# Third layer's edge stage over 79 tiles in the given order, with logits written by index

**Profile.** One profiled execution on the slowest core, in us unless ns is written; L12 is line 12 of the kernel. 1 busy time (PEld: TensorE's weight loads), 2 busy tenths in 40 slices (PEclk: granted clock), 3 DMA queues, 4 the chain that ended last, 5 costly groups with the idle time before them and its releaser, 6 DMA issues. The chain is left out here.

```text
span 2631.8 us, 39619 instructions
## 1 busy us (share of the span) xinstructions
PE 1987.8 (76%) x7874; PEld 1191.0 (45%) x7875; DVE 1423.0 (54%) x3379; ACT 831.4 (32%) x2050; POOL 882.6 (34%) x989
## 2 busy tenths in 40 slices
PE   5570089596698798976579999999996697634683
PEld 2220033253354443443258888888885353322341
DVE  5764477364200466851267777777775473310554
ACT  0210034200210102641167777777774002101000
POOL 0287065174000465620043333333330000066571
PEclk9795599798799899988789999999998798855796
DMA  1110365265200475633144444444441650010462
GB/s 51 58 40 7 104 190 172 70 181 159 114 0 3 146 207 154 197 77 128 61 140 139 140 142 137 138 142 142 142 141 52 225 187 0 32 25 6 126 173 72
DMA packets 137100, 290.92 MB, mean 111 GB/s; under 512 B 43594, under 2 KB 51376, under 8 KB 136397
## 3 DMA queue, kind: packets, MB, share of 16 engines
q0 software_dynamic: 60352, 183.84, 24.9%
q1 hardware_dynamic: 73644, 102.70, 12.0%
q10 hardware_dynamic: 3040, 3.65, 0.5%
HBM read 249.82 MB, written 40.20 MB: 110 GB/s over the span
## 5 line engine op out<-in xcount | busy, mean ns | idle before, releaser
L1018 PE MATMUL psum<-gb,oh 128*128 128x512 f32 x504 | 286.3, 659 | 0.0
L713 POOL COPY idx<-srcI 128x6 int32 (+1 forms) x84 | 20.8, 248 | 756.0 <-POOLq L221 319.2
L1541 ACT ACTIVATE units<-psum,bkvc,gkvc 128x128 f32<-128x128 f32 x672 | 239.6, 445 | 0.8 <-PE psum L1495 0.8
L1428 POOL DMA_INDIRECT qg<-d_tq,idx x84 | 79.3, 945 | 347.9 <-DVE lg L1601 346.6
L720 POOL DMA_INDIRECT gb<-d_ts,idx x168 | 159.8, 951 | 66.8 <-issue 40.2
L995 DVE TENSOR_TENSOR gb<-gb,wt 128x512 f32<-128x512 f32 x252 | 172.6, 685 | 0.1
L1297 PE MATMUL psum<-msgs,marks 128*128 128x512 f32 x336 | 167.7, 623 | 5.1 <-DVE msgs L1258 4.1
L993 DVE TENSOR_SCALAR oh<-lane,dloc 128x128 f32<-128x128 f32 x252 | 74.8, 297 | 175.8 <-PE psum L1018 71.5
L1015 PEld LDWEIGHTS psum<-wt,oh 128*128 128x128 f32 x504 | 93.3, 197 | 135.2 <-issue 133.9
L1533 ACT ACTIVATE hid<-hid,nb,rs 128x512 f32<-128x512 f32 x168 | 128.0, 809 | 53.1 <-DVE nb L1580 53.1
L1214 ACT ACTIVATE msgs<-t,srt 128x128 f32<-128x128 f32 x252 | 78.2, 388 | 200.1 <-DVE t L1242 192.7
(11 more groups left out here) (323 smaller groups left out, 4372.5 us busy)
## 6 DMA issues: line engine op xcount, KB each, us to landing
d_vd<-vout SPq DMA_DIRECT2D x84, 256.0 KB, 2.5
gb<-d_vd SPq DMA_DIRECT2D x21, 1024.0 KB, 5.5
W<-in_L_gnn_W SPq DMA_DIRECT2D x2, 4096.0 KB, 19.9
spread<-d_dlocd SPq DMA_DIRECT2D x6, 896.0 KB, 4.2
h3r<-d_h3d SPq DMA_DIRECT2D x84, 64.0 KB, 3.3
Wqkv<-in_L_gnn_Wqkv SPq DMA_DIRECT2D x1, 3072.0 KB
d_h3d<-h SPq DMA_DIRECT2D x21, 128.0 KB
gb<-d_ts,idx POOLq DMA_INDIRECT x168, 4.0
```

The source lines that it names most:

```text
L1018: pe.matmul(e.acc[:, bass.ds(blk * D, D)], e.oh[:, u, :], e.gb2[:, u, :], start=False, stop=True, skip_group_check=True).then_inc(used, 1)
L1541: i = a.activation(e.units[:, (4 * k + c) * P:(4 * k + c + 1) * P], e.ps[3 + k][:, c * P:(c + 1) * P], ACT.Relu, scale=e.gkvc[:, 4 * k + c ...
```

**Starting point.**

| what | before |
|---|---|
| device time, median of 3 | 2634.0 us |
| span of the profiled execution | 2631.8 us |
| TensorE busy | 1987.8 us (76%) |
| VectorE busy | 1423.0 us (54%) |
| ScalarE busy | 831.4 us (32%) |
| GpSimd busy | 882.6 us (34%) |
| third layer's edge stage | about 1322 to 2022 us |

**Computes.**

```python
def _mlp(x, W1, b1, g, be, W2, b2):
    hdn = x @ W1 + b1
    hdn = _ln(hdn) * g + be
    hdn = jax.nn.relu(hdn)
    return hdn @ W2 + b2
src, dst = (edge_index[0], edge_index[1])
kv_in = jnp.concatenate([h[src], edge_feat], axis=-1)      # edge_feat: 10000 x 128
k = _mlp(kv_in, hk_W1, hk_b1, hk_g, hk_be, hk_W2, hk_b2).reshape(-1, NH, HEAD)   # 16 heads of 32
v = _mlp(kv_in, hv_W1, hv_b1, hv_g, hv_be, hv_W2, hv_b2).reshape(-1, NH, HEAD)
q = _mlp(h, hq_W1, hq_b1, hq_g, hq_be, hq_W2, hq_b2).reshape(-1, NH, HEAD)
logits = jnp.sum(q[dst] * k, axis=-1) / np.float32(np.sqrt(HEAD))
mx = jax.ops.segment_max(logits, dst, num_segments=N)
ex = jnp.exp(logits - mx[dst])
den = jax.ops.segment_sum(ex, dst, num_segments=N)
alpha = ex / den[dst]
m = alpha[..., None] * v
out = jax.ops.segment_sum(m, dst, num_segments=N).reshape(N, OUT)
```

**Patch.** The edge stage of the third layer walks the 10000 edges in their given order, 79 tiles (`ET`), in place of 84 tiles of slots. The attributes are then a plain load, issued by SyncE. Source, destination and slot of each edge in the given order are brought into three tables ahead of the first layer. The logits are no longer turned on TensorE, but written by GpSimd with an index to a table in memory (`lgd`), which the feed-forward stage of the first layer fills with zeros; the softmax reads them and turns their layout with a copy on VectorE. The value rows lie by edge number, and the weighted sums fetch them by index (`idI`). All loops that fetch rows are written out without the copies of index columns. The ring of value rows has four places in place of two.

```diff
@@ scatter_records
+                g.tensor_copy(e.slotall[:, bass.ds(it * SC, SC)], e.slotbuf[:, half, :]).then_inc(kept, 1)
@@ load_sorted
+        @block.gpsimd
+        def _(g):
+            g.memset(e.ordI[:, 0:2, :], 0).then_inc(given, 1)
+            g.iota(e.ordI[:, 2, :], pattern=[[1, P]], base=SLOTS, channel_multiplier=0).then_inc(given, 1)
+            g.wait_ge(ranked, 16 * 6)
+            g.tensor_copy(e.ordF[:, :, :], e.ordI[:, :, :]).then_inc(widened, 1)
...
+            a.dma_start(e.slotd.rearrange("(p c) a -> p (c a)", c=EC), e.slotall[:, :]).then_inc(slotted, 16)
...
+            for k, tile in enumerate((e.osrc, e.odst, e.oslot)):
+                a.activation(tile[:, :], e.ps[3][:, k * ET:(k + 1) * ET], ACT.Copy).then_inc(ordered, 1)
@@ segment_softmax
+            if by_slot:
+                st(v.tensor_copy(A3, e.segB[:, 0:W].rearrange("p (j h) -> p h j", h=H)))
+                st.settle()
...
+            if by_slot:
+                sp.dma_start(e.segB[:, 0:W], e.lgd[0:SLOTS, :].rearrange("(p j) h -> p (j h)", p=P)).then_inc(io, 16)
+            else:
+                sp.dma_start(A3, e.rowd[0:H, 0:SLOTS].rearrange("h (p j) -> p h j", p=P)).then_inc(io, 16)
@@ gather_loop
+def gather_loop(g, e, name, index, table, buf, free, got, ring=RING, K=1):
+
+    for t in range(NT):
+        if t >= ring:
+            g.wait_ge(free, (t + 1 - ring) * K)
+        g.indirect_dma_start(buf[:, t % ring, :], None, table[:, :],
+                             bass.IndirectOffsetOnAxis(ap=index[:, t:t + 1], axis=0)).then_inc(got[t % ring], 16)
@@ weighted_sums: always gathers, in this layer with table e.vd and index e.idI
-                    sp.dma_start(e.gb0[:, r * U:(r + 1) * U, :],
-                                 e.vd[bass.ds(it * (U * P), U * P), :].rearrange("(u p) n -> p u n", p=P)).then_inc(got[r], 16)
+            gather_loop(g, e, name, index, table, e.gb0, msg, got.sems)
@@ ffn
+        @block.sync
+        def _(sp):
+            sp.dma_start(e.lgd[0:SLOTS, :].rearrange("(p j) h -> p j h", p=P),
+                         e.zeros[:, None, 0:16].to_broadcast([P, SEG, 16])).then_inc(blank, 16)
+            sp.wait_ge(blank, 16)
@@ l2_edges, GpSimd
+            for s in range(-5, ET + 2):
+                t = s + 5
+                if t < ET:
+                    if t >= U:
+                        g.wait_ge(added, t + 1 - U)
+                    fetch(got[0], e.gkv, e.tkv, e.osrc, t)
+                t = s + 2
+                if 0 <= t < ET:
+                    if t >= U:
+                        g.wait_ge(lgr, (t + 1 - U) * PR)
+                    fetch(got[1], e.qg, e.tq2, e.odst, t)
+                t = s - 1
+                if 0 <= t < ET:
+                    g.wait_ge(lgr, (t + 1) * PR)
+                    put(lst, e.lgd, e.lg[:, t % U, 0:H], t)
@@ l2_edges, SyncE
-                    hold(sp, (vo, it * U + (u + 1)))
-                    sp.dma_start(e.vd[bass.ds((it * U + u) * P, P), :], e.vout[:, u % 2, :]).then_inc(vst[u % 2], 16)
-                    hold(sp, (rc, it * U + (u + 1)))
-                    sp.dma_start(e.rowd[0:H, bass.ds((it * U + u) * P, P)], e.rowb[0:H, u * P:(u + 1) * P]).then_inc(rst[u], 16)
+            def store(t):
+                sp.wait_ge(vo, t + 1)
+                sp.dma_start(e.vd[t * P:(t + 1) * P, :], e.vout[:, t % U, :]).then_inc(vst[t % U], 16)
+
+            for t in range(ET):
+                n = min(P, EDGES - t * P)
+                if t >= U:
+                    sp.wait_ge(ta, t + 1 - U)
+                sp.dma_start(e.ea[0:n, t % U, :], e.attributes[t * P:t * P + n, :]).then_inc(egot[t % U], 16)
+                if t >= U:
+                    store(t - U)
@@ l2_edges, TensorE
-            steps(pe, [(1, hidden), (4, attributes), (0, keys), (3, first), (0, values), (-1, row)])
+            steps(pe, [(1, hidden), (4, attributes), (0, keys), (3, first), (0, values)])
@@ l2_edges, ScalarE
-            steps(a, [(1, units), (4, turned_in), (2, root), (2, normalize), (0, value_out), (-1, row_out)])
+            steps(a, [(1, units), (4, turned_in), (2, root), (2, normalize), (0, value_out)])
```

More of the change, by code:

```diff
@@ L20 @@
 NT = EDGES // P + 1 + NB
+ET = -(-EDGES // P)
 U = 4
@@ L464, in scatter_records @@
     nc = e.nc
-    rank, slots, staged = e.sem("rank"), e.sem("rec_slots"), e.sem("rec_staged")
+    rank, slots, staged, kept = e.sem("rank"), e.sem("rec_slots"), e.sem("rec_staged"), e.sem("rec_kept")
     written = [e.landed() + e.landed() for half in range(2)]
@@ L506, in turn @@
                                            accum_out=e.slotb[:, j:j + 1]).then_inc(rank, 1)
-                hold(v, (rank, it * (2 * SC) + 2 * SC), *[(sem, k * 16) for sem in written[half]])
+                hold(v, (rank, it * (2 * SC) + 2 * SC), (kept, it - 1), *[(sem, k * 16) for sem in written[half]])
                 v.tensor_tensor(e.slotbuf[:, half, :], e.slota[:, :], e.slotb[:, :], ALU.add).then_inc(slots, 1)
@@ L525, in _ @@
                     g.wait_ge(sem, 16 * (EC // SC // 2))
+            g.wait_ge(kept, EC // SC)
 def load_sorted(e):
@@ L537, in load_sorted, with _ @@
     sv, emb = e.sem("srt_steps"), e.sem("srt_row")
+    given, slotted, ranked = e.sem("ord_given"), e.sem("ord_slotted"), e.sem("ord_ranked")
+    widened, across, ordered = e.sem("ord_widened"), e.sem("ord_across"), e.sem("ord_done")
+    full = EDGES // P
     with nc.Block() as block:
+        @block.gpsimd
[4 more added lines that the diff above has]
+            g.tensor_copy(e.ordF[:, :, :], e.ordI[:, :, :]).then_inc(widened, 1)
+        @block.scalar
+        def _(a):
+            a.dma_start(e.slotd.rearrange("(p c) a -> p (c a)", c=EC), e.slotall[:, :]).then_inc(slotted, 16)
+            a.wait_ge(given, 2)
+            a.wait_ge(slotted, 16)
+            for k, src in enumerate((e.src_in, e.dst_in, e.slotd.rearrange("n a -> (n a)"))):
+                a.dma_start(e.ordI[0:full, k, :], src[0:full * P].rearrange("(t p) -> t p", p=P)).then_inc(ranked, 16)
+                a.dma_start(e.ordI[full:ET, k, 0:EDGES - full * P], line(src[full * P:EDGES])).then_inc(ranked, 16)
+            a.wait_ge(across, 1)
+            for k, tile in enumerate((e.osrc, e.odst, e.oslot)):
+                a.activation(tile[:, :], e.ps[3][:, k * ET:(k + 1) * ET], ACT.Copy).then_inc(ordered, 1)
+            a.wait_ge(ordered, 3)
         @block.sync
@@ L560, in _ @@
             pe.transpose(e.ps[0][0:NT, 0:P], e.srt[:, :, F_DST], e.ident[:, :]).then_inc(dt, 1)
-            pe.wait_ge(sv, 6)
+            pe.wait_ge(sv, 5)
             pe.transpose(e.ps[2][0:NT, 0:P], e.dloc[:, :], e.ident[:, :]).then_inc(local, 1)
@@ L567, in _ @@
             i.then_inc(emb, 1)
+            pe.wait_ge(widened, 1)
+            for k in range(3):
+                i = pe.transpose(e.ps[3][:, k * ET:(k + 1) * ET], e.ordF[:, k, :], e.ident[0:ET, 0:ET])
+            i.then_inc(across, 1)
         @block.vector
@@ L576, in _ @@
             st(v.tensor_copy(e.srcI[:, :], e.srt[:, :, F_SRC]))
-            st(v.tensor_copy(e.dstI[:, :], e.srt[:, :, F_DST]))
             st(v.tensor_copy(e.idI[:, :], e.srt[:, :, F_ID]))
@@ L616, in _, with segment_softmax @@
                                 ALU.is_equal).then_inc(read, 1)
-def segment_softmax(e, name, H, floor_zero):
+def segment_softmax(e, name, H, floor_zero, by_slot=False):
     nc = e.nc
@@ L694, in _ @@
         def _(sp):
-            sp.dma_start(A3, e.rowd[0:H, 0:SLOTS].rearrange("h (p j) -> p h j", p=P)).then_inc(io, 16)
+            if by_slot:
+                sp.dma_start(e.segB[:, 0:W], e.lgd[0:SLOTS, :].rearrange("(p j) h -> p (j h)", p=P)).then_inc(io, 16)
+            else:
+                sp.dma_start(A3, e.rowd[0:H, 0:SLOTS].rearrange("h (p j) -> p h j", p=P)).then_inc(io, 16)
             sp.wait_ge(ex, 2)
@@ L798, in _ @@
         def _(g):
-            gather_loop(g, e, "a0", [(e.srcI, e.tq, e.gb0)], multiplied, [got.sems])
+            gather_loop(g, e, "a0", e.srcI, e.tq, e.gb0, multiplied, got.sems)
         @block.vector
@@ L944, in sync, with weighted_sums @@
             sp.dma_start(e.h3d[:, bass.ds(t * (U * P), U * P)], e.h3[0:64, :]).then_inc(self.stored, 16)
-def weighted_sums(e, name, H, table, prefetch=()):
+def weighted_sums(e, name, H, table, index, prefetch=()):
     DH = D // H
     nc = e.nc
-    got = RingRows(e) if table is not None else [e.sem(f"{name}_got{r}") for r in range(RT)]
+    got = RingRows(e)
     used, rowin, wts = e.sem(f"{name}_used"), e.sem(f"{name}_rowin"), e.sem(f"{name}_weights")
@@ L956, in weighted_sums, with _ @@
     with nc.Block() as block:
[L957 to L965, removed]
-                    sp.dma_start(e.gb0[:, r * U:(r + 1) * U, :],
-                                 e.vd[bass.ds(it * (U * P), U * P), :].rearrange("(u p) n -> p u n", p=P)).then_inc(got[r], 16)
[L969 to L972, removed]
+        @block.gpsimd
+        def _(g):
+            gather_loop(g, e, name, index, table, e.gb0, msg, got.sems)
```

(96 more changed lines are left out.)

**Effect.** New time over old: 1.164, so slower.

The changed kernel takes 3070.0 us (median of 4 runs, 3058.87 to 3072.25) against 2635.3 us for the kernel before in the same rounds. The ratio is 1.164, 95% interval 1.161 to 1.168. The forecast was 2815 us with a range of 2750 to 2890: the right side, but 435 us lost where 181 were expected.

What follows compares the result with a forecast made beforehand. The prediction took a per-tile chain through SyncE's store and attribute load to bound the third layer's edge stage: 79 x 11.4 + 20 = 920 us against 700, +220 us, with about -35 us elsewhere, giving 2815 us, range 2750 to 2890.

Steps and rivals of the forecast that it cites:

- the ring: Third layer's edge stage: value matmuls, copy, store, attribute load and its landing follow one another every tile, about 11.4 us.
- the landing of the load: Third layer's edge stage: the 64 KB attribute load behind the store was taken to land, with wake-up, in 2.8 us.
- The clock: Third layer's edge stage: matmuls were taken at 7.35 us a tile; no term for a lower clock was given.
- The sum: Third layer's edge stage: 79 tiles x 11.4 us + 20 us = 920 us, against 700 before, +220 us.
- The fewer tiles: Third layer's edge stage: 5 tiles fewer at 8.1 us each save 40 us.
- the dropped transpose: Third layer's edge stage: no transpose of the logits, about 0.24 us in each of 79 tiles, saves 19 us.
- The written-out fetches: Row-fetching loops without index copies: 12.1 us of waits in last layer's logits, perhaps 8 us in each of two sums.
- The strongest way to the other side: Third layer's edge stage: loads come early enough, 60 us and 35 us are saved, about 2545 us; faster had chance 0.12.

**Why the side was right and the size wrong.**

The main cause of the slowdown is one line of SyncE's order. The load of a tile's attributes was issued only behind the store of value rows that had just been computed, and TensorE wanted the attributes about one microsecond after it had finished those value rows. With that order alone changed, so that each load is issued four tiles ahead of its use, the kernel took 2563.6 us in place of 3070.0, and 2.8% less than the kernel before. TensorE's waits for attributes fell from 377.5 us to the one at the start of the stage (30.4 us), which the kernel before has too. The edge stage lost 507 us against that kernel (1160 against 653 us from its first load on). TensorE's idle time makes 344 of them, and 163 are its own matmuls, the same 3081, slower because the granted clock fell behind the waits (0.84 over the stage against 0.99).

Two steps of the prediction failed, both in the size of the ring: the landing of the load was taken too short, and the matmuls behind the wait were priced at full clock. The second was the larger.

- **The ring of waits: right.** The prediction read from the order of the loop that values, copy, store, load and turn of the attributes close a ring, so that every tile pays the landing of a load. In the trace after, 75 of 79 tiles wait for it, and SyncE issues the load right behind the store each time. The wait was 4.7 us a tile; the forecast's 11.4 us a tile with 7.9 us of TensorE work (8.1 less the dropped 0.24) left 3.5.
- **The landing of the load: mis-sized.** The sum took 2.8 us, from a load of the same shape (3.3 us) and a store (2.5 us) of the kernel before. It measured 4.3 us. What failed was to look at the load and the store only, and to take less than the 3.3 us that the row of the same shape had. GpSimd's fetches of 512 and 264 KB are released at the same point of the loop: in the tile shown they start 1.8 and 0.5 us ahead of the load. With these fetches held until the load had landed, and nothing else changed, it took 2.1 us and the kernel 2824.0 us. It took 2.1 us as well in the kernel with the early loads, where the fetches start 1.2 us or more behind it. With the load issued ahead of the store but still with the fetches it took 3.3 us and the kernel 2943.9 us. The Trainium skill, page "DMA: Bandwidth & Descriptors", section "Issuing engines are not separate DMA queues", says that DMAs started by the scalar, sync or gpsimd engine run on the same 16 DMA engines and interleave. The runs agree with this as far as they go: 2.1 against 4.3 us for the same load, set by what another engine had started. At a mean DMA share of 0.25 the stage looked empty; in the 5 us of the wait the share was 0.74.
- **The clock: left out.** The prediction kept the matmuls of the ring at 7.35 us a tile, their length at full clock. After an idle 5 us in the tile shown, TensorE's granted clock was 0.50, its lower level, for the next 5.5 us, and the key matmuls came 0.43 us apart in place of 0.23. A tile's TensorE work without the wait took 14.94 - 4.71 = 10.23 us, where the kernel with the early loads had 7.97: 2.3 us a tile (an estimate from these times). With 20 matmuls without a use put into each wait the clock stayed at 1.00 and the kernel took 2957.3 us, 113 us less, although the added matmuls lengthened the start of the stage and at times ran past the landing. The Trainium skill, page "TensorE: Matmul & The Clock Gate", section "Loop structure matters more than you think", shows a loop that waits for a DMA ahead of its matmuls as the one whose clock falls to half. The trace agrees, with 0.50 behind the wait and 0.84 over the stage.
- **The sum.** The prediction had 11.4 us a tile. From the first load behind a store to the last, the measured tile is (2433.72 - 1343.26) / 73 = 14.9 us. Of the 3.5 us between them the clock makes 2.3 and the longer wait 4.7 - 3.5 = 1.2. The landing was 1.5 us longer than taken, and the small rest of the ring (the copy, SyncE's issues, and how much of it the transposes cover) came out 0.3 us shorter. On 73 tiles the 3.5 us are 258 us. The start and the end of the stage took about 18 us less than the sum gave them, so that the stage missed by 240 (1160 us from the first load on, 920 forecast), and the work outside it by 13: nearly all of the 255 us that the forecast missed.
- **The fewer tiles: right; the dropped transpose: priced too high.** The prediction had 40 + 19 = 59 us. Once the loads came in time the edge stage was 720.1 - 673.8 = 46 us shorter. From store to store a tile then took 7.97 us, against 8.05 before (means from 1400 to 1850 us), so that the dropped transpose gave back 0.08 us a tile, or about 6 us, a third of what it was priced at.
- **The written-out fetches: right in the sums, less in all.** Forecast were 8 us in each of the two sums that fetched already. From first to last large sum matmul the first layer's went from 118.4 to 109.9 us, the last layer's from 121.6 to 109.8 us, and the last layer's logits gained 10.5 us. But the third layer's sums, which used to load their rows in order and now fetch them, went from 103.8 to 113.9 us, a loss that was not in the sum. So the gain outside the edge stage was 22 us in place of 35.

The strongest way to the other side was a time of about 2545 us if the loads came early enough. That is what the kernel with the loads ahead comes near, at 2563.6 us: the change was worth having but for the order of one queue.

**What to carry to other kernels.**

When a transfer moves from one engine's queue to another, write down what stands ahead of it there and what each of those waits for; in SyncE's order here every load waited for the freshest value rows ahead of it. If the consumer of the load comes right after the producer of the store, the loop's latency is paid on every tile. The wait for the store may stay, as it did in the fastest kernel here, if the loads behind it are for tiles that are needed some steps later; the buffers that were there already allowed it. Price such a wait with the landing under the traffic that the same event releases, and add the matmuls that follow at the lower clock: here they cost more than the longer landing did.

**What was not expected of the hardware.**

- A load of 64 KB took 2.1 us, 3.3 us or 4.3 us in the same stage, by what was in flight: with the fetches held back, ahead of the store with the fetches running, and behind the store with the fetches running. The place in the queue, with a start 0.3 us earlier, made about 1 us between the last two. Behind the store with the fetches held back the load was near the shortest of the stage (1.8 us).
- The kernel with the early loads has its stores as fresh and its loads right behind them, as the slow one has; only which tile the load is for differs, and that is worth 506 us.
- Making GpSimd wait for a load that it does not use made the kernel 246 us faster, and 1580 matmuls without a use made it 113 us faster.
- Of two kernels with the same DMAs, the slow one moved 77 GB/s in the stage and the fast one 137 GB/s, and the slow one had the longer landings: a mean share says little where the transfers come in bursts.
